# A decoder layer with expert routing on one core: the first gather moved ahead of the other one-hot matrices, and fp32 identity products added to the threshold search

**Trace summary.** The page is one execution under the profiler, slowest core; times in us unless marked ns, Lnnn a source line. Parts: engine busy times, 40 slices in busy tenths (PEclk is TensorE's granted clock), DMA queues, the critical chain, the costliest instruction groups (busy, mean ns, idle before and its releaser), DMA issues. The chain is left out here.

```text
span 1985.6 us, 49674 instructions
## 1 busy us (share of the span) xinstructions
PE 1617.8 (81%) x20660; PEld 1125.9 (57%) x20660; DVE 1296.2 (65%) x3381; ACT 796.0 (40%) x1738; POOL 208.7 (11%) x221
## 2 busy tenths in 40 slices
PE   4378888899898898888998888888889885218996
PEld 2256565666666666566666666666666662215664
DVE  3665968696869685869696958686959342472311
ACT  2134444454444444445444444444444352002221
POOL 2010101010101000101010101010100000015552
PEclk7589999999999998999999998999999796658998
DMA  4001121213030303020303030303030303602232
GB/s 137 1 7 38 33 53 29 54 27 65 17 65 17 65 16 65 16 60 21 65 16 65 17 65 16 65 16 65 16 65 11 74 7 64 201 13 48 45 51 24
DMA packets 74437, 89.19 MB, mean 45 GB/s; under 512 B 12784, under 2 KB 67600, under 8 KB 70032
## 3 DMA queue, kind: packets, MB, share of 16 engines
q1 hardware_dynamic: 67968, 76.97, 16.9%
q0 software_dynamic: 6144, 8.52, 2.6%
q10 hardware_dynamic: 144, 0.88, 0.1%
HBM read 61.04 MB, written 25.30 MB: 43 GB/s over the span
## 5 line engine op out<-in xcount | busy, mean ns | idle before, releaser
L917 DVE TENSOR_TENSOR tmp<-A,T 128x30 f32<-128x30 f32 (+14 forms) x480 | 166.5, 347 | 14.0
L915 DVE TENSOR_TENSOR T<-T,tmp 128x30 f32<-128x30 f32 (+14 forms) x480 | 158.5, 330 | 14.0
L1010 DVE TENSOR_REDUCE nmax<-psX 128x2 f32<-128x512 f32 x176 | 114.2, 679 | 30.8 <-PE psX L1340 30.6
L927 DVE TENSOR_TENSOR U<-U,psB 32x256 f32<-32x256 f32 x128 | 53.4, 417 | 116.0 <-PE psB L1233 114.9
L1178 PE MATMUL psA<-ident 128*128 128x512 bf16 x330 | 112.1, 461 | 7.3 <-ACT KQT L589 7.0
L1284 PE MATMUL psB<-oT,w 128*128 128x256 f32 x512 | 117.2, 383 | 0.7 <-ACT oT L648 0.7
L499 POOL TENSOR_TENSOR bg<-gt,gam 128x32 f32<-128x32 f32 x16 | 4.0, 252 | 1077.5 <-DVE gam L880 1077.5
L1291 PE MATMUL psB<-w,gel 128*128 128x256 f32 x512 | 115.7, 379 | 1.6 <-ACT gel L657 1.6
L1672 DVE TENSOR_TENSOR y<-ps,bdn 128x256 f32<-128x256 f32 x32 | 13.4, 420 | 138.1 <-PE ps L1749 138.1
L1284 PEld LDWEIGHTS psB<-oT,w 128*128 128x128 f32 x512 | 95.9, 192 | 13.4 <-ACT oT L648 1.1
L1291 PEld LDWEIGHTS psB<-w,gel 128*128 128x128 f32 x512 | 94.9, 190 | 14.0 <-ACT gel L657 2.0
(11 more groups left out here) (302 smaller groups left out, 3910.6 us busy)
## 6 DMA issues: line engine op xcount, KB each, us to landing
q_stack<-q_scratch SPq DMA_DIRECT2D x128, 128.0 KB, 4.8
k_stack<-k_scratch SPq DMA_DIRECT2D x32, 384.0 KB, 4.9
k_scratch<-k_parts SPq DMA_DIRECT2D x96, 64.0 KB
q_scratch<-q_parts SPq DMA_DIRECT2D x96, 64.0 KB
wdn<-in_L_ffn_W_down SPq DMA_DIRECT2D x8, 640.0 KB
token_table<-hx SPq DMA_DIRECT2D x16, 264.0 KB, 2.2
xt<-in_x SPq DMA_DIRECT2D x16, 256.0 KB, 2.8
k_stack<-k_scratch SPq DMA_DIRECT2D x16, 256.0 KB, 6.2
```

Of the source, the lines that this page charges most:

```text
L915: ca.note(TT(T[:, s + 1:C, 0:m], T[:, s + 1:C, 0:m], t3, ALU.subtract))
L917: ca.note(TT(t3, A[:, s + 1:C, s:s + 1].broadcast_to([P, n, m]), T[:, s:s + 1, 0:m].broadcast_to([P, n, m]), ALU.mult))
L1010: nc.vector.tensor_reduce(nmax[:, half, :, k], ring_bank("s", h).rearrange("p (t s) -> p t s", s=S), AX.X, ALU.min).then_inc(max_ready, 1)
```

**Old kernel.**

| what | value |
|---|---|
| time, median of 3 runs | 1993.43 us (1985.78 to 1996.76) |
| profiled execution | 1987.45 us, its span 1985.6 us |
| busy, whole span | TensorE 81%, VectorE 65%, ScalarE 40%, GpSimd 11% |
| a search round, 15 of them, ending at 1757.8 us | 3.32 us |
| granted TensorE clock, 1758 to 1797 us | 0.50 |
| granted TensorE clock, 1801 to 1818 us | 1.00 |
| first gather issued / first transposes start | 1780.40 / 1791.92 us |
| first down product starts | 1807.79 us |

**Computes.**

```python
def _L0_ffn_ref(x, Wr, br, W_up, b_up, W_down, b_down):
    n_tok = b * s                      # 4096
    k = n_tok // E                     # 512 tokens for each of 8 experts
    Sm = softmax(xf @ Wr + br)
    G_t, idx_t = jax.lax.top_k(Sm.T, k)      # each expert picks its 512 best tokens
    tokens = xf[idx]
    mid = silu(einsum('keh,ehf->kef', tokens, Wu) + bu)     # F = 682
    out = einsum('kef,efh->keh', mid, W_down) + b_down
    y = zeros_like(xf).at[idx].add(G[..., None] * out)
```

**Modification.** Each round of the search, and the four small TensorE steps behind it, are followed by two or three products of the identity with 512 columns of the constants, into a PSUM bank that nothing reads until the experts overwrite it. The first expert's one-hot matrix comes alone, its product starts after half of it, and its row numbers follow at once. VectorE then waits for a one-column memset that GpSimd does behind the issue of the first gather, before it builds the other one-hot matrices. TensorE makes the row numbers of the second expert behind the first transposes and those of the third behind the first up product. The three lists of row numbers move to PSUM banks 5, 6 and 7.

```diff
@@ -1493,6 +1493,7 @@
     ties_ready, ties_ps, seln_ready, off_ps, part_ready, part_ps = (
         sem(n) for n in ("ties_ready", "ties_ps", "seln_ready",
                          "off_ps", "part_ready", "part_ps"))
+    oha_half, issued = sem("oha_half"), sem("issued")
     oha_ready, idx_ps, idx_ready = sem("oha_ready"), sem("idx_ps"), sem("idx_ready")
     gathered = [sem(f"gathered{k}") for k in range(TB)]
     tokT_ps, tokT_sb = sem("tokT_ps"), sem("tokT_sb")
@@ -1519,7 +1520,7 @@
     out_rows = out.rearrange("b s d -> (b s) d")
 
     def rows_bank(e):
-        return e if e < AHEAD else 0
+        return (5, 6, 7)[e] if e < AHEAD else 0
 
     block = ctx.enter_context(nc.Block())
 
@@ -1543,6 +1544,8 @@
 
         for e in range(TB):
             gather(e)
+            if e == 0:
+                nc.gpsimd.memset(onesL[:, 0:1], 1.0).then_inc(issued, 1)
         for e in range(E):
             pool.wait_ge(y_ready, e + 1)
             if e:
@@ -1651,6 +1654,8 @@
                 last = TT(oha[:, e % 2, f * SEG:(f + 1) * SEG, :],
                           aT[:, 0, f, e, :].unsqueeze(2).broadcast_to([P, SEG, P]),
                           iota.unsqueeze(1).broadcast_to([P, SEG, P]), ALU.is_equal)
+                if f == 0 and e == 0:
+                    last.then_inc(oha_half, 1)
             last.then_inc(oha_ready, 1)
 
         def row_numbers(e):
@@ -1659,9 +1664,12 @@
             c.link(TS(idxf[:, e], ids[:, 0:4], float(P), None, ALU.mult))
             TT(idx[:, e], idxf[:, e], ids[:, 4:8], ALU.add).then_inc(idx_ready, 1)
 
-        for e in range(AHEAD + 2):
+        one_hot(0)
+        row_numbers(0)
+        dve.wait_ge(issued, 1)
+        for e in range(1, AHEAD + 2):
             one_hot(e)
-            if 1 <= e <= AHEAD:
+            if 2 <= e <= AHEAD:
                 row_numbers(e - 1)
 
         for e in range(E):
@@ -1680,35 +1688,48 @@
     @block.tensor
     def _(pe):
         mm, tr = nc.tensor.matmul, nc.tensor.transpose
+        def full_array(count):
+
+            for _ in range(count):
+                mm(ps[:, 7, :], ident, con[:, 0:512], start=True, stop=True)
+
         for f in range(NH):
             last = tr(ps[:, 0, f * P:(f + 1) * P], smax[:, f].rearrange("p e s -> p (e s)"), ident)
         last.then_inc(es_ps, 1)
         with pe.Fori(0, DIGITS) as i:
             pe.wait_ge(cnt_ready, i + 1)
             mm(ps[:, 1, 0:3], same_expert, cnt[:], start=True, stop=True).then_inc(tot_ps, 1)
+            full_array(2)
         pe.wait_ge(ties_ready, 1)
         mm(ps[:, 2, 0:1], same_expert, ties[:, 0:1], start=True, stop=True)
         mm(ps[:, 3, 0:1], before, ties[:, 1:2], start=True, stop=True).then_inc(ties_ps, 1)
+        full_array(2)
         pe.wait_ge(seln_ready, 1)
         mm(ps[:, 4, 0:1], before, seln[:], start=True, stop=True).then_inc(off_ps, 1)
+        full_array(2)
         pe.wait_ge(part_ready, 1)
         for k in range(2):
             for f in range(NH):
                 last = tr(ps[:, 5, (k * NH + f) * P:(k * NH + f + 1) * P], partF[:, k, f * P:(f + 1) * P], ident)
         last.then_inc(part_ps, 1)
+        full_array(3)
 
         def rows_of(e):
-            pe.wait_ge(oha_ready, e + 1)
+            if e:
+                pe.wait_ge(oha_ready, e + 1)
             if e >= AHEAD:
                 pe.wait_ge(tokT_sb, min(e - AHEAD + 2, E))
             for k in range(TILES):
                 f, s = divmod(k, SEG)
+                if e == 0 and s == 0:
+                    pe.wait_ge((oha_half, oha_ready)[f], 1)
                 last = mm(ps[:, rows_bank(e), 0:8], oha[:, e % 2, k, :], rid[:, f, e, s, :],
                           start=(k == 0), stop=(k == TILES - 1))
             last.then_inc(idx_ps, 1)
         def turn(e):
             pe.wait_ge(gathered[e % TB], 16 * NSLOT * (e // TB + 1))
-            pe.wait_ge(idx_ready, min(max(e - 1, 0) + AHEAD, E))
+            if e > 1:
+                pe.wait_ge(idx_ready, min(e - 1 + AHEAD, E))
             if e:
                 pe.wait_ge(tokT_sb, e)
             for r in range(NSLOT):
@@ -1716,10 +1737,10 @@
                     last = tr(ps[:, c, r * P:(r + 1) * P], tok[:, e % TB, r, c * P:(c + 1) * P], ident)
             last.then_inc(tokT_ps, 1)
 
-        for e in range(AHEAD):
-            rows_of(e)
+        rows_of(0)
         pe.wait_ge(w_in, 16 * len(loads))
         turn(0)
+        rows_of(1)
         for e in range(E):
             pe.wait_ge(tokT_sb, e + 1)
             for k in range(FCH - 1):
@@ -1735,8 +1756,12 @@
                     last = mm(ps[rest, 2 + (FCH - 1) % 4, tokens], wup[:, e // GRP, c, (FCH - 1) * P:F],
                               tokT[:, e % 2, c, tokens], start=(c == 0), stop=(c == KC - 1))
             last.then_inc(up_ps, 1)
+            if e == 0:
+                rows_of(2)
             if e + 1 < E:
                 turn(e + 1)
+            if e == 0:
+                pe.wait_ge(idx_ready, AHEAD)
             pe.wait_ge(mid_ready, (e + 1) * FCH)
             if e:
                 pe.wait_ge(y_ready, e)
```

**Effect.** The edit saved 0.69% of the run time.

The changed kernel takes 1980.02 us, the median of 20 runs (1970.35 to 1987.58), against 1994.62 us before (20 runs, 1984.23 to 1999.70). The ratio is 0.9931 with a 95% interval of 0.9917 to 0.9945: faster by 0.7%. Of 1994.62 us that ratio is 13.8 us (11.0 to 16.6); the two medians themselves differ by 14.6. The profiled execution of after took 1978.1 us, with a span of 1976.3 us.

The account below looks back on a forecast made before the run. One chain in the second phase's routing part (search, one-hot matrices, first gather, first expert) was taken to set the end, with TensorE mostly idle. Savings of 2.5 + 1.2 + 7 = 10.7 us off 1993.4 gave 1983 us, range 1975 to 1991.

Parts of the forecast that it names:

- The search: Second phase's threshold search: two or three rounds at 4.0 us until the clock rises, then about 3.0; 15 rounds save some 2.5 us.
- The short steps behind the search: Four short TensorE steps after the threshold search, 2.8 us in all, were to save about 1.2 us more.
- The gather issued 3.8 us sooner: First row numbers wait for one one-hot build (4.45 us) and half a product series (0.6), not two builds (8.90).
- VectorE standing still makes the issue cheap: GpSimd's four issues of the first gather, with VectorE idle: about 9.6 us of issue becomes 5 to 6.
- What is given back: Second gather lands about 1799 us, where the first up product ends; row-number products put 1.8 us of TensorE work on the path.
- 7 us net at the first down product: Start of the first expert's down product: about 1800.8 us instead of 1807.8, 7 us earlier; from there bound by TensorE as before.
- The sum: Whole kernel: 2.5 + 1.2 + 7 = 10.7 us off 1993.4, about 1983 us.
- The way to slower: Clock stays at half through the search, rounds 4.0 us (10 us in all), second gather 4 us late: about 1997 us; slower 0.05.

**Why the prediction was right, and where its steps were off.**

Forecast were 1983 us, in a range of 1975 to 1991, with a chance of 0.50 for faster and 0.45 for no change. Measured were 1980.02 us and a gain of 0.7%. The time lies in the range, and both mechanisms of the forecast were at work. That their sum came so close is partly luck: two misses cancel in the search, and one term leaves out 1.0 us of TensorE's work.

The main cause of the gain is the order of the first gather: with that order and no identity products, the second phase took 272.80 us instead of 279.06, 6.26 of the 10.09 us that the whole change saves in that phase. About half of that is VectorE's standing still while GpSimd issues the gather: without its wait the phase was 3.42 us longer than after. The identity products alone save 3.33 us.

- **The search, 2.5 us forecast by a higher clock.** From the phase's first transposes to the first test for ties, before took 1757.87 - 1706.58 = 51.29 us and after 1755.94 - 1707.37 = 48.57: 2.72 us. The size was right because two misses cancel. Two or three rounds were to cost 4.0 us until the clock rose; only one was late, by 0.3 us (3.65 between two products instead of 3.32), since the granted clock was 1.00 one pair of products after they began. Later rounds were to take about 3.0 us; they took 3.11, as the product that the next step waits for went from 0.60 us only to 0.40, not to half. The Trainium skill, "TensorE: Matmul & The Clock Gate", section "What's actually happening", says that the throttled clock is the default and that activity releases it. This trace agrees: 0.50 with TensorE busy 8.23 of 46 us, 1.00 with it busy 30.18 of 41.90 us, and 0.50 again once the added products had stopped.
- **The short steps behind the search, 1.2 us forecast.** They gave 1.06 us (3.78 up to the first one-hot matrix, less 2.72).
- **The gather issued 3.8 us sooner.** Measured were 3.63: from the first one-hot matrix to the issue, 5.83 us instead of 9.46.
- **VectorE standing still makes the issue cheap, 5 to 6 us for about 9.6.** The four issues took 4.94 us, and from issue to transposes 6.89 us instead of 11.52. It is the standing still that does it: without VectorE's wait the four issues took 9.33 us and the phase was 3.42 us longer. The Trainium skill, "SBUF — State Buffer", section "Who interferes with whom", says that a VectorE instruction with two inputs in SBUF contends with a GpSimd instruction that reads SBUF. The one-hot comparison has two such inputs, and the runs agree that an issue beside it takes 1.69 to 2.96 us instead of 0.95 to 1.17; which access of GpSimd it is that waits, no run here shows.
- **What is given back, 1.8 us forecast, and 7 us net at the first down product.** The forecast had the second gather land just when the first expert's up product ends, about 1799 us, added 1.8 us for two series of row-number products on the path, and so had the first down product at 1800.8 instead of 1807.8 us. This sum leaves out the second expert's transposes, which TensorE also does before that down product (1.02 us before, 1.09 after). With the forecast's own pieces, a gather 3.8 us sooner, 9.6 us of issue become 5.5, and 1.8 us given back, the net is 3.8 + 4.1 - 1.8 = 6.1 us and not 7. Net were 3.63 + 4.63 - 2.16 = 6.10 us. So the 7 was 0.9 us too much, and that 6.1 is met so exactly is luck, as each of the three pieces was off a little. The 2.16 us are: the up product starts 0.47 us later after the transposes (3.63 against 3.16), as the second expert's row numbers stand in between and wait for their one-hot matrix; it runs 0.47 us longer (11.13 against 10.66); the third expert's row numbers behind it cost 0.9; and the wait for the second gather 0.3.
- **The sum.** Forecast were 10.7 us; the second phase became 10.1 us shorter. The ratio of the 20 runs gives more, 13.8 us (11.0 to 16.6). The same kernel, measured again beside other runs of before, had a ratio of 0.9954 (0.9933 to 0.9974), which holds the 0.9949 that 10.1 us make. Its second phase was the same within 0.13 us, while the start of that phase moved by 8.6 us. So the first phase, whose code is unchanged, varies by nearly as much as the change is worth, and the 20 times of the kernel before lie 15.5 us apart. Where the other 3.7 us of the first comparison (0.9 to 6.5 by its interval) come from, no trace here settles.
- **The way to slower** (a clock that stays at half, rounds of 4.0 us) did not happen: one round took 3.65 us, and the others 3.11 or less.

**What to carry to other kernels.**

When one engine's long instructions run beside the issue of an indirect gather that the chain waits for, look at the durations of the issues: here 9.3 us became 4.9 by letting VectorE stand idle. The idle engine cost little, because TensorE uses the next one-hot matrix only behind the first expert's transposes, and waited 0.81 us for it there; without the idling, the second gather began no sooner (81.28 us into the phase against 80.97). Products that nobody reads can pay where short TensorE steps lie on the chain and the gaps hold them, but the gain is limited to those steps: 0.60 to 0.40 us a round, and nothing for the work that came after a gap. After pulling one gather forward, follow the next one: here the chain moved to the second gather at once. Of the 2.2 us that went back, though, its wait is 0.3; the rest is TensorE's row-number products, now between the first expert's steps, and an up product that ran longer.

**What the runs showed of the hardware that was not expected.**

The granted clock came back within one pair of added products, 3.36 us long, and it was 1.00 through the rounds that followed, in which TensorE was busy 30.18 of 41.90 us. A small fp32 product (128x3) gained only a third from the doubled clock, 0.60 to 0.40 us in the chain; the 512-column products fell from 0.84 to about 0.49 us a record. VectorE was not slowed where it slowed GpSimd: two one-hot instructions took 4.49 us beside the gathers' issue and 4.50 us (1767.95 us in the chain of after) without any. Two executions of the changed kernel began the second phase 8.6 us apart, yet ran it within 0.13 us of each other.
